# Query softmax of a ViT layer: one exponential of ScalarE per head, with bias and accumulator, in place of two passes of VectorE

**Profile.** One profiled execution on the slowest core, in us unless ns is written; L12 is line 12 of the kernel. 1 busy time (PEld: TensorE's weight loads), 2 busy tenths in 40 slices (PEclk: granted clock), 3 DMA queues, 4 the chain that ended last, 5 costly groups with the idle time before them and its releaser, 6 DMA issues.

```text
span 270.0 us, 4983 instructions
## 1 busy us (share of the span) xinstructions
PE 247.7 (92%) x1544; PEld 159.5 (59%) x1544; DVE 180.6 (67%) x539; ACT 143.9 (53%) x263; POOL 82.2 (30%) x98
## 2 busy tenths in 40 slices
PE   6388689999999867999999999999999999999993
PEld 5277679999998867544544455445445444444440
DVE  1587279999997577766866776776776686665222
ACT  1061144557855723567457557656656647646540
POOL 8112536567762540332033033033023123110000
PEclk9779799999999997999999999999999999999999
DMA  7991011100153000000000000000000000000101
GB/s 140 234 180 46 37 39 40 41 13 32 39 184 167 2 0 4 1 0 19 2 19 19 0 19 19 0 19 19 15 5 19 19 0 19 19 1 19 23 0 39
DMA packets 18959, 10.25 MB, mean 38 GB/s; under 512 B 11950, under 2 KB 17710, under 8 KB 18816
## 3 DMA queue, kind: packets, MB, share of 16 engines
q1 hardware_dynamic: 16704, 8.88, 13.4%
q10 hardware_dynamic: 2112, 1.05, 2.0%
q0 software_dynamic: 128, 0.13, 0.2%
HBM read 5.86 MB, written 4.19 MB: 37 GB/s over the span
## 4 chain that ended last, share of the span: by engine, by line
PE 65%; DVE 15%; POOL 6%; ACT 5%; issue 4%; DMA 3%; DVEq 0%; POOLq 0%
PE ps L999 24%; PE ps L991 13%; PE ps L992 11%; PE ps L1011 4%; DMA w_rows<-in_L_attn_Wv_dram 3%; PE ps L976 3%; PE ps L819 2%; POOL xc L328 2%; PE ps L969 2%; DVE s L581 2%; DVE kdiag L617 2%; ACT x_sb L412 2%; DVE qmax L593 2%; DVE s L566 2%; DVE h_sb L559 1%
## 5 line engine op out<-in xcount | busy, mean ns | idle before, releaser
L503 ACT ACTIVATE hid<-ps 128x1024 f32<-128x1024 f32 x64 | 65.5, 1023 | 48.7 <-PE ps L992 47.3
L999 PE MATMUL ps<-hid,w_sb 128*64 128x512 f32 x256 | 69.0, 618 | 0.1
L991 PE MATMUL ps<-xhl,w_hh 128*128 128x512 f32 x128 | 56.4, 440 | 1.3 <-ACT xm L493 1.3
L992 PE MATMUL ps<-xm,w_aug 82*128 82x512 f32 x128 | 50.5, 395 | 0.0
L363 POOL TENSOR_TENSOR rstd<-var,minus_half 128x4 f32<-128x4 f32 x16 | 16.1, 1007 | 108.7 <-DVE var L719 103.5
L991 PEld LDWEIGHTS ps<-xhl,w_hh 128*128 128x128 f32 x128 | 24.3, 190 | 19.0 <-ACT hid L503 13.0
L999 PEld LDWEIGHTS ps<-hid,w_sb 128*64 128x64 f32 x256 | 12.6, 134 | 23.7 <-issue 22.7
L870 PE MATMUL ps<-w_bd,x_pt 128*128 128x128 f32 x192 | 26.7, 285 | 0.0
L870 PEld LDWEIGHTS ps<-w_bd,x_pt 128*128 128x128 f32 x192 | 26.0, 201 | 0.7
L992 PEld LDWEIGHTS ps<-xm,w_aug 82*128 82x128 f32 x128 | 24.4, 191 | 2.8
L493 ACT ACTIVATE xm<-ps 18x128 fp32r<-18x128 f32 x64 | 17.1, 267 | 14.2 <-PE ps L982 13.6
(11 more groups left out here) (112 smaller groups left out, 396.5 us busy)
## 6 DMA issues: line engine op xcount, KB each, us to landing
residual_by_patch<-h_sb SPq DMA_DIRECT2D x8, 256.0 KB, 2.0
h<-residual_by_patch SPq DMA_DIRECT2D x1, 2048.0 KB, 8.0
out_dram<-xc SPq DMA_DIRECT2D x16, 128.0 KB, 2.0
x_sb<-in_x_dram ACTq DMA_DIRECT2D x4, 256.0 KB, 7.7
x_sb<-in_x_dram SPq DMA_DIRECT2D x4, 256.0 KB, 8.9
w_raw<-in_L_ffn_W_dram SPq DMA_DIRECT2D x2, 256.0 KB
posb<-in_L_tok_pos_embed_dram SPq DMA_DIRECT2D x1, 256.0 KB, 10.4
aug_raw<-in_L_ffn_W_dram SPq DMA_DIRECT2D x1, 256.0 KB
```

The source lines that it names most:

```text
L503: nc.scalar.activation(hid[:, pair % 2], ps[:, at:at + 2, :], ACT.Gelu).then_inc(hid_ready, 1)
L991: nc.tensor.matmul(ps[:, bank, :], w1_hh[:, e, :], xhl[p][:], start=True, stop=False)
L992: mm = nc.tensor.matmul(ps[:, bank, :], w_aug[:, e * HID:(e + 1) * HID], xm[p][:], start=False, stop=True)
L999: mm = nc.tensor.matmul(ps[k * E:(k + 1) * E, B_DOWN, :], w2_sb[:, 2 * pair + k, :], hid[:, pair % 2, k, :], start=False, stop=(pair == 3) ...
```

**Timings so far.**

| what | before |
|---|---|
| device time, median of 3 (lowest to highest) | 271.67 us (271.33 to 273.27) |
| span of the profiled execution | 270.0 us |
| TensorE matmul busy | 247.7 us (92%) |
| VectorE busy | 180.6 us (67%) |
| ScalarE busy | 143.9 us (53%) |
| GpSimd busy | 82.2 us (30%) |
| mean granted TensorE clock | 0.973 of full speed |

**Task.**

```python
h = tok(x, W, b, pos_embed)                  # (8, 1024, 64)
# _to_heads: (R, C, E) -> (1, H, C, R * hd), H = 8, hd = 8, R = 8, C = 1024
q = _to_heads(xn @ Wq.T + bq, R, C, H, hd)   # xn: layer norm of h
k = _to_heads(xn @ Wk.T + bk, R, C, H, hd)
v = _to_heads(xn @ Wv.T + bv, R, C, H, hd)
q = jax.nn.softmax(q, axis=-1) * sqrt(R * hd)   # over 64 values of one head
k = jax.nn.softmax(k, axis=-2)
context = einsum('bhnd,bhne->bhde', k, v)
out = einsum('bhnd,bhde->hbne', q, context)
h = h + out
h = h + ffn(layernorm(h))                    # top 2 of 8 experts
```

**Change tried.** ScalarE computes exp(q - max) from PSUM in eight instructions, one per head, with the negated maximum as bias and the sum as accumulator. The subtraction and the sum of VectorE are gone. In the programs of the engines some operations stand elsewhere: on ScalarE the queries' exponential is ahead of the scaling of the context; on VectorE and TensorE the embedding of group s+2 is earlier.

```diff
 # ScalarE
             def exp_queries(g):
-                act.wait_ge(qsub_done, g + 1)
-                nc.scalar.activation(eq[:, g % 2].rearrange("c h (r d) -> c r h d", r=R), qb[:, g % 2], ACT.Exp)\
-                    .then_inc(eq_ready, 1)
+                act.wait_ge(qmax_ready, g + 1)
+                if g >= 2:
+                    act.wait_ge(qinv_ready, g - 1)
+                for h in range(NH):
+                    ins = nc.scalar.activation(eq[:, g % 2, h, :].rearrange("c (r d) -> c r d", r=R),
+                                               ps[:, B_Q, :].rearrange("c (r h d) -> c r h d", r=R, h=NH)[:, :, h],
+                                               ACT.Exp, bias=qmax_neg[:, g % 2, h:h + 1],
+                                               accum_out=qsum[:, g % 2, h:h + 1])
+                ins.then_inc(eq_ready, 1)
...
             for s in STEPS:
+                at_block(exp_queries, s)
                 at_block(context_scaled, s - 1)
-                at_block(exp_queries, s)
                 at_block(keys_max_copy, s)
 # VectorE
             def queries_max(g):
                 dve.wait_ge(q_ps, g + 1)
-                nc.vector.tensor_reduce(qmax[:, g % 2], bank(B_Q).rearrange("c r h d -> c h r d"), AX.XY, ALU.max)\
-                    .then_inc(qmax_ready, 1)
-
-            def queries_minus_max(g):
-                dve.wait_ge(qmax_ready, g + 1)
-                nc.vector.tensor_tensor(qb[:, g % 2], bank(B_Q),
-                                        qmax[:, g % 2].unsqueeze(1).unsqueeze(3).to_broadcast([P, R, NH, HD]),
-                                        ALU.subtract).then_inc(qsub_done, 1)
+                if g >= 2:
+                    dve.wait_ge(eq_ready, g - 1)
+                nc.vector.tensor_reduce(qmax_neg[:, g % 2], bank(B_Q).rearrange("c r h d -> c h r d"), AX.XY, ALU.max,
+                                        negate=True).then_inc(qmax_ready, 1)
...
-            def queries_sum(g):
+            def queries_inverse(g):
                 dve.wait_ge(eq_ready, g + 1)
-                nc.vector.tensor_reduce(qsum[:, g % 2], eq[:, g % 2], AX.X, ALU.add).then_inc(qsum_ready, 1)
-
-            def queries_inverse(g):
-                dve.wait_ge(qsum_ready, g + 1)
                 nc.vector.reciprocal(qinv[:, g % 2], qsum[:, g % 2]).then_inc(qinv_ready, 1)
...
                 at_block(keys_max_of_h, s)
-                at_block(queries_minus_max, s)
+                at_block(embed, s + 2)
                 at_block(keys_max, s)
                 at_block(keys_inverse, s - 1)
                 at_block(keys_diagonal, s)
-                at_block(embed, s + 2)
                 at_block(sum1, s + 2)
                 at_block(keys_minus_max, s)
                 at_block(mean1, s + 2)
-                at_block(queries_sum, s)
                 at_block(attended, s - 1)
...
             keys_diagonal(LAST)
-            queries_minus_max(LAST)
             keys_minus_max(LAST)
             keys_inverse(LAST - 1)
-            queries_sum(LAST)
             queries_inverse(LAST)
 # TensorE
             def project_queries(g):
                 pe.wait_ge(xnt_ready, g + 1)
                 if g:
-                    pe.wait_ge(qsub_done, g)
+                    pe.wait_ge(eq_ready, g)
                 project(g, B_Q, 1, q_ps)
...
                 if g == LAST:
-                    pe.wait_ge(qsub_done, NH)
+                    pe.wait_ge(eq_ready, NH)
...
                 at_block(project_keys, s)
+                at_block(embed, s + 2)
                 at_block(context, s - 1)
                 at_block(keys_max, s)
-                at_block(embed, s + 2)
```

More of the change, by code:

```diff
@@ L134, in bass_vit_layer_kernel @@
         kb = sb("kb", [P, 2, R, NH, HD])
-        qb = sb("qb", [P, 2, R, NH, HD])
         eq = sb("eq", [P, 2, NH, E])
@@ L138, in bass_vit_layer_kernel @@
         vb = sb("vb", [P, 2, NH, E + 1])
-        qmax = sb("qmax", [P, 2, NH])
+        qmax_neg = sb("qmax_neg", [P, 2, NH])
         qsum = sb("qsum", [P, 2, NH])
@@ L185, in bass_vit_layer_kernel @@
         emb_ps, h_ready, xc_ready, sq_ready = sem("emb_ps"), sem("h_ready"), sem("xc_ready"), sem("sq_ready")
-        s1_ready, s2_ready, kmax_ready, qsum_ready = sem("s1_ready"), sem("s2_ready"), sem("kmax_ready"), sem("qsum_ready")
+        s1_ready, s2_ready, kmax_ready = sem("s1_ready"), sem("s2_ready"), sem("kmax_ready")
         mean_ready, var_ready, rstd_ready = sem("mean_ready"), sem("var_ready"), sem("rstd_ready")
         xn_ready, xnt_ps, xnt_ready = sem("xn_ready"), sem("xnt_ps"), sem("xnt_ready")
-        q_ps, qmax_ready, qsub_done, eq_ready = sem("q_ps"), sem("qmax_ready"), sem("qsub_done"), sem("eq_ready")
+        q_ps, qmax_ready, eq_ready = sem("q_ps"), sem("qmax_ready"), sem("eq_ready")
         eqt_ps, eqt_ready, qinv_ready = sem("eqt_ps"), sem("eqt_ready"), sem("qinv_ready")
```

**After the run.** New time over old: 1.0177, so slower.

| what | before | after |
|---|---|---|
| device time, median of 4 runs each (lowest to highest) | 271.5 us (270.78 to 273.27) | 275.93 us (274.3 to 276.5) |
| ratio, 95% interval | | 1.0177 (1.0141 to 1.0213), some 4.8 us |
| span of the profiled execution | 270.0 us | 273.5 us |
| VectorE busy | 180.6 us | 169.7 us |
| ScalarE busy | 143.9 us | 157.9 us |

The kernel became slower. The ratios in this document compare runs on the same chip. They leave out executions over 1.5% above the fastest of their kernel: six of eleven without the accumulator, three of ten with one exponential in group 7 alone and two of ten with it in groups 4, 5 and 7, where the medians, which count all, are 1.013, 1.006 and 0.994 of the median before.

A forecast was written before the change was run, and what follows sets the result against it. The prediction took VectorE and TensorE as tight together in the attention steps, TensorE busy throughout and VectorE 6.93 of 7.60 us. Its terms, -1 + 2 + 2 = +3 us, gave 274.7 us, range 270.5 to 280.

The forecast's parts named there:

- the end of the attention: Behind the loop: eight small exponentials take 2.6 us on the chain of waits where one took 0.50 us; +2 us.
- the ordinary steps: Steady attention steps of 7.60 us: VectorE loses two passes, each step changes by 0 to 0.3 us in favour; about -1 us.
- the two steps behind the rounding: Attention steps after FFN weight rounding: ScalarE goes over 7.60 us, late exponentials push kmax_all and the keys; +2 us together.
- The price of a head: On ScalarE, each of the eight small exponentials costs 0.32 us, about 2.6 us for eight, a net 2.0 us.
- At 0.15 us for an exponential: Attention steps: exponentials from PSUM cost only 0.15 us, ScalarE stays far from full, each step shrinks by 0.5 us; 268.5 us.
- At 0.45 us: Attention steps: if each small exponential costs 0.45 us, every step waits for ScalarE; near 281 us.

**Why the prediction was right about the direction and short in one term.**

The kernel became slower because eight small exponentials with an accumulator take 2.36 us in ScalarE's queue where one large one took 0.50 to 0.52 us, and in three of the eight groups that queue is what the others wait for. The largest part is the last group: the end of the attention grew from 9.56 to 13.16 us, 1.82 us by the exponentials themselves and 1.78 us because TensorE, which idled 2.1 us meanwhile, did the products behind them at half clock. With one exponential put back in that group alone the ratio to the kernel before fell from 1.0177 to 1.0010; put back in the two groups behind the rounding alone it fell to 1.0095; put back in all three it was 0.9962. The prediction had added up +3 us (-1 in the ordinary steps, +2 in the two steps behind the rounding, +2 at the end); the ratio gives +4.8 us and the medians +4.4. Its direction was right, and most of what it lacked is 1.6 us in the last of these terms.

- **The price of a head: the size right, in part by luck.** The prediction took 0.32 us from the 64x64 activations with a scale from SBUF, 2.6 us for eight; measured 0.29 and 2.36 us. That row has no accumulator, and without one a head took 0.20 us (1.62 us for eight): the price was too high for the exponential, and the 0.09 us that the accumulator adds were not in it. The Trainium skill (ScalarE: Activation LUTs, "What ACT_TABLE_LOAD costs") gives an activation with a bias from SBUF about 280 ns and 0.833 ns for each element, and says that two in a row overlap by about 93 ns. By that page I estimate a row of 333 ns for 64 elements, and the rows of the kernel without the accumulator are 326 ns in the mean, so the trace agrees. By the same page I estimate 240 ns from one to the next, where that kernel has 200, so there the measurement decides.
- **Ordinary steps, -1 us in all: the size nearly right, the cause wrong.** The prediction let them shrink because VectorE lost two passes. They stayed at 7.62 us. TensorE is busy for all of the 7.62 us: the step had this length with VectorE busy 6.95, 6.40 or 5.40 us in it, and after the change its chain of waits holds work of TensorE alone. What was gained, 0.84 us, lies in steps 0 and 1 (8.66 to 8.03 and 7.84 to 7.63 us) and did not come from the missing passes: the kernel with both VectorE passes back and the new order of the queues has the same two lengths. The 0.63 us of step 0 are less certain, as TensorE was granted 0.80 and 0.79 of its clock there; where other executions with the new order had the full clock, step 0 took 6.41 or 6.42 us.
- **The two steps in which ScalarE comes late from rounding weights, +2 us: the size right, the path another.** They took 8.37 and 9.09 us against 7.62, 2.22 us in all, and with one exponential in these two groups 7.61 and 7.63 us. The step behind them was longer too, by 0.24 us, and came back with them. The path was another than forecast: the prediction named the copy of the keys' maxima, but what TensorE waited for, 0.52 and 1.23 us, was the scaled context, which had been moved behind the exponentials on ScalarE. Eight exponentials with the scaling still ahead of them were not run, so what this order adds is not shown.
- **The end of the attention, +2 us for eight exponentials on the chain of waits instead of one: the term that failed.** It was +3.60 us. The exponentials themselves were priced well (1.82 us), but what their wait does to TensorE was left out. The granted clock fell from 1.00 to 0.50 during the wait, from 2.4 to 1.2 GHz, so that the last context took 1.99 us where it had 1.15, and the eight products behind it 2.02 where they had 1.10. With idle transposes of the identity in the wait the clock stayed at 1.00 and the stretch was 1.78 us shorter. The Trainium skill (TensorE: Matmul & The Clock Gate, "What's actually happening") says that the throttled clock is the default and that activity releases it; this trace agrees, with 1.00 ahead of the wait, 0.50 behind it and 1.00 again by 99 us, after products without a break.
- **What was given back, for which the prediction had no term.** In the profiled execution before the change the clock fell about ten microseconds later, on transposes whose only purpose is to keep it up. They took 4.50 us there and 2.84 us after the change. So the profiled span grew by only 3.5 us (-0.66 up to step 1, +2.24, +3.60 and -1.68 behind the attention), while the ratio says 4.8 us. This return is not a rule. With one exponential in the two groups behind the rounding alone, and likewise with eight exponentials without their accumulator, the clock fell at both places (4.50 us again). With one exponential in the last group alone it fell at neither (2.84 us). Why the clock falls there in some executions and not in others stays open.
- **The other outcomes that the prediction named.** At 0.15 us for an exponential it let every step shrink by 0.5 us. At 0.20 us, without the accumulator, the ordinary steps stayed at 7.62 us. At 0.45 us it let every step wait for ScalarE, and named 281 us. By its own rows ScalarE would then have 4.10 - 0.63 + 3.60 = 7.1 us of work in a step of 7.60, so that time does not follow from them.

**What to carry to other kernels.**

In this kernel, work moved from a busy engine to an idle one was free only where the other engine's queue was not waited for. Look for the places where it is: here the last group behind the loop and two steps with extra work, while the same eight instructions cost nothing in five other groups. Splitting one pass into eight had its price even without the accumulator (1.62 us for eight, 0.50 for one), and the accumulator was a second row each time (2.36 us). And when a change makes TensorE wait, as here for 1.4 or 2.1 us, work out what the products behind the wait cost at half clock too.

**What the runs showed of the hardware.**

- An accumulator on an activation is a row of its own (ACTIVATION_READ_ACCUMULATOR, 217 ns in the mean), which overlaps its neighbours: it lengthened the stream by 0.09 us per head (0.29 against 0.20).
- In a wait of TensorE from 90.7 to 92.85 us the granted clock fell to 0.50 at 92.0 us and stayed there until 98.8 us; it stayed at 1.00 when 18 idle transposes filled the wait. Without the accumulator, with a wait of 1.4 us, it fell as well. With a wait of 0.25 us, in the kernel before and with one exponential in the last group, it did not fall there.
- Idle transposes that are meant to keep the clock up are themselves a place where a fall of the clock costs time: 26 of them took 2.84 us at full clock and 4.50 us with a fall in them, in four of the eight profiled executions.
